# One-function sigmoid and work moved between engines in the feed-forward part of a sandwich layer

**Profile.** How to read it: one execution, slowest core, us unless ns; L and a number is a source line. 1 busy time by engine, 2 the same in 40 slices (tenths; PEclk the granted TensorE clock), 3 DMA queues, 4 the chain that set the end, 5 groups by cost and what they waited for, 6 DMA issues and landing times.

```text
span 716.6 us, 15819 instructions; the slowest of 8 cores (711.0 to 716.6 us)
## 1 busy us (share of the span) xinstructions
PE 605.1 (84%) x4593; PEld 326.1 (45%) x4680; DVE 542.9 (76%) x1092; ACT 534.1 (75%) x1060; POOL 276.4 (39%) x251
## 2 busy tenths in 40 slices
PE   0878889889889899998988999896977898798994
PEld 0434445445555554545555554453533343343441
DVE  3663688999989988889888889867459739839334
ACT  2125779979989989888988898988846493684874
POOL 3552031341341353574375356311063175254404
PEclk9999999999999999999999999998998899899997
DMA  6999789989889989899898978699833317350233
GB/s 154 176 193 165 140 158 173 155 177 167 139 168 171 140 173 174 153 169 178 170 166 175 171 129 165 141 250 284 194 118 78 129 36 229 119 177 27 91 118 118
DMA packets 202739, 111.21 MB, mean 155 GB/s; under 512 B 181408, under 2 KB 184736, under 8 KB 202272
## 3 DMA queue, kind: packets, MB, share of 16 engines
q1 hardware_dynamic: 197536, 95.52, 61.1%
q0 software_dynamic: 5120, 14.68, 14.2%
HBM read 62.99 MB, written 23.59 MB: 121 GB/s over the span
## 4 chain that ended last, share of the span: by engine, by line
PE 50%; DVE 17%; issue 10%; ACT 7%; DVEq 6%; DMA 5%; POOL 2%; ACTq 2%; SPq 0%; POOLq 0%
PE PS L545 20%; PE PS L608 7%; PE PS L699 6%; PE PS L730 5%; DMA wbig<-wqkv 4%; PE PS L629 4%; PE PS L742 3%; PE PS L538 3%; DVEq L894 2%; DVE sneg L791 2%; ACT Pn L995 2%; DVE tmpAB L772 2%; DVE tmpAB L769 2%; PE PS L757 2%; DVE PT L834 1%
## 5 line engine op out<-in xcount | busy, mean ns | idle before, releaser
L791 DVE CUSTOM_DVE_ANT_0 sneg<-PS,mqs 128x640 f32<-128x640 f32 (+1 forms) x272 | 215.9, 814 | 57.4 <-PE PS L608 54.7
L995 ACT ACTIVATE Pn<-sneg,nm 128x640 bf16<-128x640 f32 (+1 forms) x272 | 220.6, 813 | 18.8 <-DVE nm L791 18.7
L1161 POOL TENSOR_TENSOR kqnat<-tmpAB 128x512 bf16<-128x512 f32 x74 | 94.3, 1277 | 261.0 <-DVE tmpAB L772 257.8
L545 PE MATMUL PS<-wbig,xll 128*128 128x512 bf16 x730 | 173.5, 379 | 10.3 <-DVE tmpAB L772 8.6
L608 PE MATMUL PS<-kT,qEO 128*128 128x128 bf16 (+3 forms) x646 | 109.4, 274 | 9.1 <-DVE nm L791 8.3
L545 PEld LDWEIGHTS PS<-wbig,xll 128*128 128x128 bf16 x768 | 69.5, 98 | 82.7 <-issue 11.9
L608 PEld LDWEIGHTS PS<-kT,qEO 128*128 128x128 bf16 x656 | 53.8, 98 | 50.9 <-issue 20.1
L699 PE MATMUL PS<-wout_b,oTs 128*128 128x512 bf16 x257 | 61.1, 378 | 4.9 <-issue 2.3
L757 PE MATMUL PS<-wbig,xll 128*128 128x512 bf16 x250 | 59.6, 390 | 5.1 <-DVE sneg L892 4.6
L629 PE MATMUL PS<-v_nat,PT 128*128 128x64 bf16 x1344 | 61.6, 193 | 0.1
L769 DVE TENSOR_TENSOR tmpAB<-PS,sb_tabs 128x512 f32<-128x512 f32 x74 | 50.8, 687 | 13.4 <-PE PS L558 8.4
(11 more groups left out here) (100 smaller groups left out, 991.0 us busy)
## 6 DMA issues: line engine op xcount, KB each, us to landing
xb<-x_ext SPq DMA_DIRECT2D x20, 512.0 KB, 5.5
x2spill<-xb SPq DMA_DIRECT2D x17, 512.0 KB, 2.9
wbig<-wqkv POOLq DMA_DIRECT2D x12, 512.0 KB, 23.6
wbig<-wff SPq DMA_DIRECT2D x12, 512.0 KB, 5.4
kT<-x2spill SPq DMA_DIRECT2D x9, 512.0 KB, 7.0
out<-kT SPq DMA_DIRECT2D x9, 512.0 KB, 3.0
tmpAB<-x2spill SPq DMA_DIRECT2D x7, 512.0 KB, 6.4
v_nat<-x2spill SPq DMA_DIRECT2D x7, 512.0 KB, 8.7
```

What stands on the lines that cost most here:

```text
L545: last = pe.matmul(PSf[:, col:col + 512], xlt_part(t, c * 128, 128), wslice(base, c, lo, 512), start=(c == 0), stop=(c == 7))
L791: ve.tensor_tensor_reduce(out=sneg[:, dst + lo:dst + 640], in0=PSf[:, col + lo:col + 640], in1=mqs[:, mcol + lo:mcol + 640], scale=-0.125, ...
L995: sc.activation(Pn[:, dst + lo:dst + 640], sneg[:, src + lo:src + 640], AF.Exp, bias=nm[:, hc:hc + 1], scale=-1.0, accum_out=rs[:, hc:hc + ...
L1161: gp.tensor_tensor(dst[:, (i % 2) * 512:(i % 2) * 512 + 512], tmpA[:, toff:toff + 512], tmpB[:, toff:toff + 512], ALU.add).then_inc(S["nat ...
```

**Starting point.**

| | us |
|---|---|
| median of 3 runs | 717.68 (717.19 to 718.24) |
| the profiled execution: its own time | 718.14 |
| its span on the slowest core | 716.6 (cores 711.0 to 716.6) |
| TensorE matmuls busy | 605.1 (84%) |
| VectorE busy | 542.9 (76%) |
| ScalarE busy | 534.1 (75%) |
| GpSimd busy | 276.4 (39%) |

**Computes.**

```
x = x + _layernorm(_L0_attn_ref(_layernorm(x), w_qkv, w_out))   # 16 heads, window 512, rotary q and k
x = x + _layernorm(_L0_ffn_ref(_layernorm(x), W_r, W_k, W_v, mu_r, mu_k))

def ffn(x):                        # row t of x_prev is row t-1 of x, zeros in row 0
    xr = mu_r * x + (1.0 - mu_r) * x_prev
    xk = mu_k * x + (1.0 - mu_k) * x_prev
    r = sigmoid(xr @ W_r.T)
    k_act = square(relu(xk @ W_k.T))
    return r * (k_act @ W_v.T)
```

**Modification.** ScalarE makes the sigmoid in one pass with its sigmoid function. The inverse deviations of the last two attention tiles, of the tiles 5 to 16 before the feed-forward part and of all output tiles become an addition and a power on GpSimd, which then makes the scaled mean too. The normalisation of tiles 5 to 16 goes from VectorE to ScalarE. The receptance mix of the super-tiles 1 to 3 goes from one pass on VectorE to a scaled copy on ScalarE (into one of two float32 buffers) and an addition on GpSimd. The sums of the outputs 0 to 14 go from GpSimd to VectorE. The key products now wait for the key mixes alone, the receptance products for the receptance mixes. The numbers of the steps are set anew.

```diff
+LATE = 18
...
-FK0 = 316
+FK0 = 318
 FK0_STEP = 2
 FR0 = 334
...
-ITEM0 = {1: 320, 2: 345, 3: 369}
-ITEM_STEP = {1: 3, 2: 2, 3: 3}
-ITEM_SLOT = {"ld": -6, "stats3": -1, "rstd3": -1, "norm3": 1, "tx": 3}
-MIX_START = {1: 337, 2: 358, 3: 382}
-MIX_STEP = {1: 3, 2: 3, 3: 3}
+ITEM0 = {1: 319, 2: 341, 3: 366}
+ITEM_STEP = {1: 5, 2: 2, 3: 3}
+ITEM_SLOT = {"ld": -6, "stats3": -1, "rstd3": -1, "norm3": 0, "tx": 3}
+MIX_START = {1: 338, 2: 358, 3: 382}
+MIX_STEP = {1: 3, 2: 4, 3: 3}
...
-POOL_STEP = 3
+POOL_STEP = 5
...
+RMIX_LAG = 4
+SMIX_LAG = 3
+OUT_LAG = {"ff": 2, "rstd4": 2, "nb4": 2, "t2": 3, "ob": 6, "store": 13, "res": -5}
+WF_SLOT = {"wfk": 306, "wfr": 317, "wfv": 327}
...
-FULL_SLOT = 334
+FULL_SLOT = 332
...
-                            pe.wait_ge(S["mix"], sup)
+                            pe.wait_ge(S["mix"], 8 * sup)
...
+                            pe.wait_ge(S["mixr"], 8 * sup)
...
+                if i >= 7:
+                    ve.wait_ge(S["nb3"], i - 6)
...
-                                        ALU.mult, ALU.add)
-                last = ve.scalar_tensor_tensor(d, d, mus[:, c:c + 1], xp, ALU.mult, ALU.add)
-                if c == 7:
-                    last.then_inc(S["mix"], 1)
+                                        ALU.mult, ALU.add).then_inc(S["mix"], 1)
+
+            def mix_receptance(gp, u):
+
+                sup, c = divmod(u, 8)
+                d = xr_half[sup % 2][:, c * 512:(c + 1) * 512]
+                xp = bass.AP(x2T, x2_home[sup] + c * 520 + 7, [[8320, 128], [1, 512]])
+                gp.wait_ge(S["mud"], u - 7)
+                gp.wait_ge(S["mix"], u - 7)
+                gp.tensor_tensor(d, mixfs[u % 2][:, 0:512], xp, ALU.add).then_inc(S["mixr"], 1)
+
+            def scaled_difference(sc, u):
+
+                sup, c = divmod(u, 8)
+                if u == 8:
+                    sc.wait_ge(S["mix0"], 32)
+                    sc.wait_ge(empty_sem("q1", NT - 1), empty_cnt("q1", NT - 1))
+                sc.wait_ge(S["dif"], u + 1)
+                if u >= 10:
+                    sc.wait_ge(S["mixr"], u - 9)
+                sc.activation(mixfs[u % 2][:, 0:512], xr_half[sup % 2][:, c * 512:(c + 1) * 512], AF.Copy,
+                              scale=mus[:, c:c + 1]).then_inc(S["mud"], 1)
...
+            def outputs(eng, g):
+
+                lo = SPLIT if g == 15 else 0
+                fo = (g % 2) * 1024
+                eng.wait_ge(S["t2"], g + 1)
+                eng.wait_ge(S["res%d" % (g % 6)], 16 * (g // 6 + 1))
+                eng.tensor_tensor(res_tile(g)[:, lo:1024], res_tile(g)[:, lo:1024], ffb[:, fo + lo:fo + 1024],
+                                  ALU.add).then_inc(S["ob" if g < 15 else "obl"], 1)
...
-                ve.wait_ge(S["sig"], u + 1)
+                ve.wait_ge(empty_sem("fr", u), empty_cnt("fr", u))
...
-                sc.activation(r, PSf[:, col:col + 512], AF.Exp, bias=0.0, scale=-1.0).then_inc(empty_sem("fr", u), 1)
-                sc.drain()
-                sc.activation(r, r, AF.Ln, bias=1.0, scale=1.0)
-                sc.drain()
-                sc.activation(r, r, AF.Exp, bias=0.0, scale=-1.0).then_inc(S["sig"], 1)
+                sc.activation(r, PSf[:, col:col + 512], AF.Sigmoid).then_inc(empty_sem("fr", u), 1)
...
+                    i = tile_at(n, "norm3")
+                    if i is not None and i >= 5:
+                        sc.wait_ge(S["nb3"], i - 4)
+                        sc.wait_ge(S["mm"], mm_no("tx", i - 2) if i >= 7 else mm_no("qt", NT - 1))
+                        sc.activation(xl2_part(i, 0, 1024), x2_tile(i), AF.Identity, bias=stat2(st3, i, 15, 1),
+                                      scale=stat2(st3, i, 14, 1)).then_inc(S["xl2"], 1)
...
-                    g = tile_at(n, "rstd4")
-                    if g is not None:
-                        sc.wait_ge(S["mv4"], g + 1)
-                        rstd_of(sc, st4, g, "rstd4")
...
+            def rstd_pool(gp, tab, done):
+
+                gp.tensor_scalar(tab[:, 14:15], tab[:, 13:14], EPS, 1.0, ALU.add, ALU.mult)
+                gp.drain()
+                gp.tensor_tensor(tab[:, 14:15], tab[:, 14:15], CH, ALU.pow).then_inc(S[done], 1)
+                gp.drain()
+
+            def scaled_mean(gp, tab, done):
+
+                gp.tensor_scalar(tab[:, 15:16], tab[:, 12:13], tab[:, 14:15], -1.0, ALU.mult, ALU.mult).then_inc(
+                    S[done], 1)
...
+                        if t < LATE:
+                            gp.wait_ge(S["rstd2"], t - QT0 + 1)
+                        else:
+                            gp.wait_ge(S["mv2"], t - QT0 + 1)
+                            gp.wait_ge(S["t1n"], t - QT0 - 1)
+                            rstd_pool(gp, stat(st2, t, 0, 16), "rstd2")
+                        scaled_mean(gp, stat(st2, t, 0, 16), "nb2")
+                    i = tile_at(n, "rstd3")
+                    if i is not None and i >= 5:
+                        gp.wait_ge(S["mv3"], i + 1)
+                        gp.wait_ge(S["xl2"], i - 1)
+                        rstd_pool(gp, stat2(st3, i, 0, 16), "rstd3")
+                        scaled_mean(gp, stat2(st3, i, 0, 16), "nb3")
                     u = tile_at(n, "dif")
                     if u is not None:
                         difference(gp, u)
+                    u = tile_at(n, "rmix")
+                    if u is not None:
+                        mix_receptance(gp, u)
...
-                    if g is not None and g < 15:
-                        gp.wait_ge(S["rstd4"], g + 1)
-                        gp.tensor_scalar(stat2(st4, g, 15, 1), stat2(st4, g, 12, 1), stat2(st4, g, 14, 1), -1.0,
-                                         ALU.mult, ALU.mult).then_inc(S["nb4"], 1)
+                    if g is not None:
+                        gp.wait_ge(S["mv4"], g + 1)
+                        if g >= 2:
+                            gp.wait_ge(S["t2"], g - 1)
+                        rstd_pool(gp, stat2(st4, g, 0, 16), "rstd4")
+                        if g < 15:
+                            scaled_mean(gp, stat2(st4, g, 0, 16), "nb4")
                     g = tile_at(n, "ob")
-                    if g is not None:
-                        lo = SPLIT if g == 15 else 0
-                        fo = (g % 2) * 1024
-                        gp.wait_ge(S["t2"], g + 1)
-                        gp.wait_ge(S["res%d" % (g % 6)], 16 * (g // 6 + 1))
-                        gp.tensor_tensor(res_tile(g)[:, lo:1024], res_tile(g)[:, lo:1024], ffb[:, fo + lo:fo + 1024],
-                                         ALU.add).then_inc(S["ob"], 1)
+                    if g == 15:
+                        outputs(gp, g)
```

More of the change, by code:

```diff
@@ L83 @@
 MASK_OFF = 7
-ITEM0 = {1: 320, 2: 345, 3: 369}
-ITEM_STEP = {1: 3, 2: 2, 3: 3}
-ITEM_SLOT = {"ld": -6, "stats3": -1, "rstd3": -1, "norm3": 1, "tx": 3}
-MIX_START = {1: 337, 2: 358, 3: 382}
-MIX_STEP = {1: 3, 2: 3, 3: 3}
+ITEM0 = {1: 319, 2: 341, 3: 366}
[3 more added lines that the diff above has]
+MIX_STEP = {1: 3, 2: 4, 3: 3}
 DIF0 = 182
 DIF_STEP = 16
-POOL_STEP = 3
+POOL_STEP = 5
 DIF_LEAD = 3
-OUT_LAG = {"ff": 2, "rstd4": 2, "nb4": 3, "t2": 3, "ob": 5, "store": 12, "res": 0}
-WF_SLOT = {"wfk": 305, "wfr": 316, "wfv": 327}
+RMIX_LAG = 4
+SMIX_LAG = 3
+OUT_LAG = {"ff": 2, "rstd4": 2, "nb4": 2, "t2": 3, "ob": 6, "store": 13, "res": -5}
+WF_SLOT = {"wfk": 306, "wfr": 317, "wfv": 327}
 WF_STEP = 2
@@ L135, in slot_table @@
             table[("dif", n - DIF_LEAD)] = 8 * sup + c
+            table[("rmix", n + RMIX_LAG)] = 8 * sup + c
+            table[("smix", n + SMIX_LAG)] = 8 * sup + c
         table[("dif", DIF0 + DIF_STEP * c)] = c
@@ L338, in build_nc @@
             mixf = xl2a.ap().bitcast(F32)
+            mixfs = (mixf, tabs)
             ffb = sneg[:, 0:2048]
@@ L528, in sync_program @@
                         lo = SPLIT if g == 15 else 0
-                        sync.wait_ge(S["ob"], g + 1)
+                        if g < 15:
+                            sync.wait_ge(S["ob"], g + 1)
+                        else:
+                            sync.wait_ge(S["obl"], 1)
                         sync.dma_start(out=d_out[g * 128:(g + 1) * 128, lo:1024], in_=res_tile(g)[:, lo:1024]).then_inc(
@@ L738, in tensor_program @@
                             pe.wait_ge(S["wfr"], 64)
+                        elif j == 0:
+                            pe.wait_ge(S["mixr"], 8 * sup)
                         wait_bank(pe, "fr", u)
@@ L807, in norm3 @@
                 ve.wait_ge(S["rstd3"], i + 1)
-                if 1 <= i < 5:
+                if i >= 1:
                     ve.wait_ge(S["mm"], mm_no("tx", i - 1))
[L810 to L813, removed]
                 ve.tensor_scalar(xl2_part(i, 0, 1024), x2_tile(i), stat2(st3, i, 12, 1),
@@ L951, in vector_program @@
                     i = tile_at(n, "norm3")
-                    if i is not None:
+                    if i is not None and i < 5:
                         norm3(ve, i)
@@ L971, in vector_program @@
```

(27 more changed lines are left out.)

4 lines of the change are left out of this document (removed), and 2 rows, old and new, of the table SEMS.

**Outcome.** The edit saved 1.7% of the run time.

The changed kernel takes 705.3 us (705.19, 705.30 and 706.38; a fourth execution, 777.34 us, ran with one half of the chip at a lower clock; such executions and cores are left out here and below), against 717.8 us for the kernel before in the same comparison (717.19 to 718.24). The ratio is 0.9834, with a 95% interval of 0.9818 to 0.985: 12 us faster.

A forecast was written before the change was run, and what follows sets the result against it. The prediction took VectorE to bound two feed-forward stretches and mostly TensorE elsewhere. Of 20 us lost it expected three quarters, 15 us, back, with perhaps half a microsecond lost in the tail: 702.5 us, range 693 to 712.

The forecast's parts named there:

- VectorE bounds these stretches: Feed-forward part, 540:560 and 600:620 us: VectorE busy 19.4 and 18.7 of 20 us, TensorE at 63 and 61 matmuls against 93.
- the first stretch: Window 540:560 us of the feed-forward part: VectorE busy 19.4 of 20 us, 30 matmuls lacking against 93, near 6.5 us.
- Receptance mixes and normalisations off VectorE: Feed-forward part: VectorE loses 24 mixes and 12 normalisations, gains 15 sums; net 15 to 20 us, more on the path.
- the two stretches: Windows 540:560 and 600:620 us, said to be bound by VectorE; 30 and 32 matmuls lacking, near 6.5 us each.
- a little lighter: ScalarE: loses two 0.63 us passes per receptance unit and most Ln and Exp pairs, gains 12 normalisations and 24 scaled copies.
- The rival: GpSimd, in order: slow powers or additions slowed beside VectorE make each super-tile wait, 722 us; chance of slower 0.08.
- a load on VectorE of 20 us: VectorE gains 15 output sums of 1024 elements, estimated at 1.3 us each, 20 us together.
- grows a little: GpSimd's total: it loses 15 sums and gains 24 additions and the powers.
- 20 us lost, of which three quarters back: Feed-forward part: the two VectorE stretches, third super-tile and stretch before 540 lose 20 us; 15 us expected back.
- the half microsecond of the tail: After the last statistics at 708.72, a power on GpSimd replaces Ln and Exp and may cost half a microsecond.
- two stretches of 6.5 us and 7 for the rest: Loss in 540:560 and 600:620, near 6.5 us each, and 7 us for the third super-tile and the stretch before 540.

**Why the prediction was right in its time and wrong in part of its reason.**

**The time.** 702.5 us was forecast, in 693 to 712; 705.3 was measured against 717.8, a ratio of 0.9834 (0.9818 to 0.985). Right in direction and within the range.

**The main cause.** TensorE's key products of the third super-tile (number 2) begin 12.9 us earlier: at 602.4 us now, at 615.3 before (medians over the cores). The time from the key products of super-tile 1 to these fell from 62.2 to 49.8 us, 12.4 of the 12.5 us measured; the other stages cancel. Two waits make this up. First, VectorE begins the mixes for these products 11.9 us earlier (581.8 before, 569.9 now). It doesn't get through them faster, their stretch lasts 27.2 us before and 32.3 now, so the last key mix ends 6.8 us earlier. Second, 6.1 us go behind that mix: before, the products stood in TensorE's order behind transposes that waited 6.84 us for a normalisation on VectorE, itself behind the mixes; now they follow the last key mix within 0.2 us. The second part is the work of the new step numbers: with the old ones 4.8 to 9.3 us pass there, with the new ones 0.2 to 0.9, on whichever engine the normalisation is. A kernel with the one-pass sigmoid and the powers alone, and every mix, normalisation, sum and step where it had been, took 708.1 us; its stretch of mixes was 27.2 us as well, and began at 572.0.

**The step that failed in part: "VectorE bounds these stretches".** The prediction read a busy share of VectorE (18.7 of 20 us in 600:620) and a slow TensorE as "VectorE has too much work here". TensorE did wait for VectorE, which ran without a pause from 584.80 to the last mix. But VectorE had stood idle for 11.88 us just ahead of that, on the profiled core from 572.92 to 584.80, for a chain that ran through ScalarE's order: a normalisation behind statistics that waited 3.25 us for ScalarE, the copy of the transposed tile 4.4 us after the transposes, then a gap of 3.44 us on GpSimd ahead of the first difference. A window that begins after 584 shows the busy engine and hides the wait that made it late. In the first stretch, 540:560, the reading holds better: with the receptance mixes back on VectorE the way to super-tile 1's key products took 4.5 us more, with the normalisations back 8.5 more, of which 4.5 had been won ahead of it.

**The moves.** Receptance mixes and normalisations off VectorE were to bring the gain, the mixes by standing ahead of their products. The moves with their new step numbers alone brought 11.7 us (706.1), but as a second way to the same earlier start: VectorE's wait ahead of the first mix was 2.65 us, and super-tile 2's key products came 13.1 us earlier, 7.3 by the earlier mixes and 5.8 behind the last of them. The moves do take time off the mixes, from 36.4 us with the new numbers alone to 29.7; but the new numbers had spread them from 27.2, so against the kernel before nothing is left of it. With the receptance mixes alone put back on VectorE the kernel took 710.1 us; a loss of 4.5 was ahead of super-tile 1's key products, in the first of the two stretches, and the stage that ends with super-tile 2's key products stayed at 50.2 against 49.8. The moves with their numbers and the two functions (one-pass sigmoid and powers) are substitutes, 11.7 and 9.7 us alone and 12.5 together, which no sum of terms by engine would have shown.

**ScalarE "a little lighter".** Lighter it is, 510.4 us busy against 534.1, but the two sigmoid passes saved, its largest cut, were worth nothing beside the moves: with all three passes back the kernel took 703.5 us. Between the last tile's statistics and the first mix there was no sigmoid pass at all in the kernel before until 583.47, and what counted on this way was when ScalarE came to a tile's copies. The sigmoid and the powers were not tried apart on the old kernel, so which of the two carries the 9.7 us is read from the trace alone: of the 9.2 us by which the first mix came earlier there, 2.6 were won between the last tile's statistics and its copy, 3.3 between the copy and the mix, where GpSimd's gap had been, and 3.3 ahead of the statistics.

**GpSimd.** The rival held that GpSimd, in order, would become the wait, with 722 us. In the kernel as changed it doesn't: a power is 0.55 us, and GpSimd is busy 17.90 of 20 us in 540:560 with TensorE at 95 matmuls. It is near, though. With the output sums left on GpSimd the same window has 17.89 us busy and only 70 matmuls: VectorE waited 4.86 us for a sum of GpSimd's, TensorE 4.83 for the mix behind it, and the kernel takes 713.0 us. The prediction counted the sums as a load on VectorE of 20 us (measured 21.7) and on GpSimd's side as a total that "grows a little" (276.4 to 302.2); it didn't say that the other moves need the room that the sums leave there.

**The step numbers**, which the prediction did not weigh at all, carry the moves: with the old numbers and everything else changed the kernel took 719.7 us, ratio 1.0032 (0.9979 to 1.0084), because TensorE waited 13.4 us for ScalarE's normalisations instead of 2.8. The new numbers alone took 722.9 us.

**The sum.** "20 us lost, of which three quarters back" was near by luck of opposite misses. (717.7 less 15, plus the half microsecond of the tail, is 703.2 and not 702.5.) The stages between the first receptance product and the last super-tile's keys gave 18.7 us, more than 15, and not in the parts forecast: two stretches of 6.5 us and 7 for the rest were counted, and 3.9 came up to super-tile 1's key products, 12.4 up to those of 2 and 2.4 up to those of 3. Against this stand 2.9 us by which the first receptance product comes later, not forecast: with the normalisations back on VectorE it came 4.5 us earlier. And the tail grew by 3.3 us (10.5 to 13.8) where half a microsecond was allowed. The deviation by power did cost 0.36 us (from the end of the statistics to the scaled mean 1.22 us instead of 0.86). Most of the rest, 2.3 us, is the sum of the output tile before the last, now on VectorE behind the last tile's work, with its store ahead of the last one in the queue: with that one sum moved ahead, the tail was 11.5 us and the time 704.1.

**What stayed the same.** From super-tile 3's key products to the last matmul every kernel of the study needs 41.6 us, and TensorE is busy for all of the 20 us in 660:680: there it is the bound, as the prediction said of the stretches outside VectorE's.

**What to carry to other kernels.**

Where an engine looks like the bound of a stretch, find when its busy run begins and what it waited for just before: here 9.7 us came with that engine's work unchanged, most of it by shorter waits on the way to its first instruction. Find also what stands between the end of that run and the work that waits for it: 6 us lay there. In programs that go through fixed steps, a piece of work moved to another engine needs a new place in that engine's order, and a new order needs the move; the moves and functions at the old steps (719.7 us) and the new steps alone (722.9) were worth nothing here. Look at the last tiles by themselves: a sum that is harmless on an engine in 14 tiles cost 2.3 us in the one whose store stands ahead of the last.

**What was not expected of the hardware.**

The first drain in GpSimd's program (those at the kernel's very start not counted) was followed by 3.44 us in which the profile's rows show no work, in all eleven kernels and once in each; later drains had 0.15 to 0.19 us. Where it came early (485.66) no cost of it is seen: the kernel with the functions alone reached its first receptance product 0.5 us sooner than the kernel before. Where it came late (583.66) it stood on the way to the mixes. That the drain is its cause is read from its place and not tested.

VectorE and GpSimd hold each other up, in both directions: VectorE's sum of 1024 elements took 1.22 us alone and 2.02 beside GpSimd's sum; its mix 0.73 alone, 1.5 beside GpSimd's differences and 2.85 when it began inside a GpSimd addition of 2.81; and GpSimd's addition on 128 x 1 values, 0.19 us alone, took 1.01 when it began 0.26 us into VectorE's sum, and ended 0.05 after it. The Trainium skill, "SBUF — State Buffer", section "Who interferes with whom", says that a VectorE instruction with two SBUF inputs contends with a GpSimd instruction that reads SBUF, and of contention for the shared ports in general that issue order decides who blocks. This case's trace agrees: the small addition, begun second, ended with the sum (695.28 and 695.23), and the mix begun 0.52 us into GpSimd's addition ended 0.56 us after it.

The one-pass sigmoid cost ScalarE one table load. ScalarE's time line in the changed kernel:

```profile
518.68 1.28 ACT L1075 ACT_TABLE_LOAD   x1
519.97 0.60 ACT L1075 ACTIVATE qEO<-PS 128x512 f32<-128x512 f32 x1
```

It is the only one after the start of the kernel, as Ln and Exp are not used behind it. The Trainium skill, "ScalarE: Activation LUTs", section "What ACT_TABLE_LOAD costs", gives about 1283 ns for the load, which agrees, and 1380 ns more for a drain, which this trace doesn't show: the next pass began at 519.97, 0.01 us after the load.
